# Layer-one features of edges kept as feature blocks, and loaded by the second-layer sweeps over edges

### What is the reference?

```python
def _sage_conv(h, src, dst, num_nodes, W_l, b, W_r):
    msg = h[src]
    agg = jax.ops.segment_sum(msg, dst, num_segments=num_nodes)
    deg = jax.ops.segment_sum(jnp.ones((src.shape[0],), h.dtype), dst, num_segments=num_nodes)
    agg = agg / jnp.maximum(deg, 1.0)[:, None]
    return agg @ W_l + b + h @ W_r            # h: the node's own features

def _gcn_layer(x, row, col, ew, W, b, n):     # row and col end with a loop of every node to itself
    deg = jax.ops.segment_sum(ew, col, num_segments=n)
    dis = jnp.where(deg > 0, jax.lax.rsqrt(jnp.maximum(deg, 1e-12)), 0.0)
    norm = dis[row] * ew * dis[col]
    msg = (x @ W)[row] * norm[:, None]
    return jax.ops.segment_sum(msg, col, num_segments=n) + b

x = _layernorm(x + message_layer(x, src, dst, edge_attr))
h = relu(_sage_conv(x, ...));  x = _layernorm(x + _sage_conv(h, ...))
h = relu(_gcn_layer(x, ...));  x = _layernorm(x + _gcn_layer(h, ...))
x = _layernorm(x + attention_layer(x, src, dst))
```

### What does the change do?

A hidden stage (1 or 3) stores its features as they lie, features on partitions, in addition to the rows. Stages 2 and 4 load this block as "tT" in place of the rows "tr", and the steps that turned the rows (on TensorE, and the copy on ScalarE in stage 2) are left out. The step times and phases of the message sweep and of all four edge sweeps are new, so that the order of steps on every engine changes; of these one list is shown.

```diff
+        own_features = {n: dram(f"own_features{n}", [EG * D, GR]) for n in (1, 3)}
...
+            own = own_features.get(stage if hidden else stage - 1)
...
-            ST = Steps(lanes, "stored", {1: ["h1"], 2: ["x2", "x2s"], 3: ["h2s"], 4: ["x3"]}[stage], 16)
+            ST = Steps(lanes, "stored", {1: ["h1T", "h1"], 2: ["x2", "x2s"], 3: ["h2sT", "h2s"], 4: ["x3"]}[stage], 16)
...
-                    sp.dma_start(tr[b][:], dram_rows(table[source], row)).then_inc(LD.sem[b], 16)
+                    if hidden:
+                        sp.dma_start(tr[b][:], dram_rows(table[source], row)).then_inc(LD.sem[b], 16)
+                    else:
+                        sp.dma_start(tT[b][:], own[bass.ds(k * (slots * D) + b * D, D), :]).then_inc(LD.sem[b], 16)
...
+                elif step == "features":
+                    if gcn:
+                        wait_alone(sp, *DV.done("h_scaled", k, b))
+                    else:
+                        wait_alone(sp, *AC.done("h", k, b))
+                    sp.dma_start(own[bass.ds(k * (slots * D) + b * D, D), :], yT[b][:]).then_inc(ST.sem[b], 16)
...
-                    if not gcn:
+                    if stage == 1:
                         pe.wait_ge(*AC.done("tT", k, b))
+                    elif stage == 2:
+                        pe.wait_ge(*LD.all(k, b))
...
-                    dve.wait_ge(*PE.done("tT", k, b))
-                    ins = nc.vector.tensor_tensor(v[b][:], ring.bank(me, "tT", b)[:], agg[b][:], ALU.add)
+                    if hidden:
+                        dve.wait_ge(*PE.done("tT", k, b))
+                        ins = nc.vector.tensor_tensor(v[b][:], ring.bank(me, "tT", b)[:], agg[b][:], ALU.add)
+                    else:
+                        dve.wait_ge(*LD.all(k, b))
+                        ins = nc.vector.tensor_tensor(v[b][:], tT[b][:], agg[b][:], ALU.add)
...
-            chain += [("pe", "tT", .5)]
-            chain += [("dve", "weighted", .9)] if gcn else [("act", "tT", .6)]
+            chain += [("pe", "tT", .5)] if hidden else []
+            chain += [("dve", "weighted", .9)] if gcn else [("act", "tT", .6)] if hidden else []
...
+                chain += [("sp", "features", 0)]
...
             sweep(timed(edge_stream(part, lanes[0:6], ring, 2), 0,
-                                 (1.91, 8, 0.5, 0.5, 0.47, 1.5, 0.77, 1.02, 0.85, 0.6, 1, 0.92, 0.7, 0.66, 1, 3)),
-                  timed(dense_stream(part, lanes[6:9], ring, dense_from[2], dense_shares[2]), 0,
...
+                                 (3, 8, 0.86, 1.49, 0.8, 1.07, 0.54, 0.77, 1, 1.3, 0.7, 0.77, 1, 3)),
+                  timed(dense_stream(part, lanes[6:9], ring, dense_from[2], dense_shares[2]), 0.496,
```

More of the change, by code:

```diff
@@ L1423, in edge_stream @@
             z, squares = tr, tT
-            PE = Steps(lanes, "pe_done", ["sT", "tT"] + {
+            PE = Steps(lanes, "pe_done", ["sT"] + (["tT"] if hidden else []) + {
                 1: ["h", "rows"], 2: ["o", "o_rows"], 3: ["h", "rows"], 4: ["o", "o_rows", "sums"]}[stage])
-            AC = Steps(lanes, "act_done", {1: ["tT", "h", "rows"], 2: ["tT", "o", "squares", "inv", "by_dis"], 3: ["h", "rows"],
+            AC = Steps(lanes, "act_done", {1: ["tT", "h", "rows"], 2: ["o", "squares", "inv", "by_dis"], 3: ["h", "rows"],
                                            4: ["o", "squares", "inv", "ln4_inv", "out"]}[stage])
@@ L1627, in edge_stream @@
                 "sT": ("dve", DV, "weighted" if gcn else "agg"),
-                "tT": ("dve", DV, "self") if gcn else ("act", AC, "tT"),
+                **({"tT": ("dve", DV, "self") if gcn else ("act", AC, "tT")} if hidden else {}),
                 **({"h": ("act", AC, "h"), "rows": ("act", AC, "rows")} if hidden else
@@ L1816, in build @@
             sweep(timed(message_stream(part, lanes[0:5], ring), 0,
-                                 (3.64, 8.47, 0.2, 0.71, 0.35, 0.29, 0.5, 2.4, 1.2, 1.2, 0.7, 1.97, 1.97, 0.7, 0.97, 1.06, 0.35,
+                                 (3.64, 8.47, 0.2, 0.71, 0.4, 0.32, 0.62, 2.4, 1.2, 1.2, 0.7, 1.97, 1.97, 0.7, 0.97, 1.06, 0.6,
                                   1.32, 1, 0.52, 0.5, 0.85, 0.86, 0.8, 1.76, 0.5, 0.68, 0.8, 3)),
                   timed(dense_stream(part, lanes[5:10], ring, dense_from[0], dense_shares[0]), 0.5,
[L1820 to L1824, removed]
+                                 (7.22, 1.05, 1, 0.75, 0.6, 1.15, 1.17, 0.84, 0.51, 1, 0.99, 0.9, 0.63, 0.76, 0.58, 0.8, 1, 0.9,
+                                  1.28, 1.23, 1.27, 0.52, 0.88, 0.81, 1.05, 0.36, 1.07, 0.82, 1.22, 2.4, 0.9, 0.89, 0.86, 0.57,
+                                  0.14, 1.62, 0.78, 0, 0.9, 3.8)),
+                  timed(src_found_stream(part, lanes[10:15]), 0.629,
+                                 (5.33, 5.49, 2.34)))
         with ExitStack() as part:
@@ L1867, in build @@
             sweep(timed(edge_stream(part, lanes[0:6], ring, 1), 0,
[L1868 to L1872, removed]
+                                 (5, 7.94, 0.53, 0.57, 2.12, 1.5, 0.55, 2, 0.7, 0.05, 0.86, 0.7, 2.8)),
+                  timed(dense_stream(part, lanes[6:10], ring, dense_from[1], dense_shares[1]), 0.967,
+                                 (6, 0.9, 0.93, 0.44, 0.6, 0.6, 1, 0.9, 0.97, 1.11, 1.52, 0.9, 1.2, 0.9, 0.9, 1, 1.17, 0.9, 1,
+                                  0.9, 1.79, 0.65, 1.12, 1, 0.9, 0.9, 1, 0.9, 1, 0.9, 0.9, 1.2, 0.41, 0.81, 0, 1.66, 1.15, 0,
+                                  0.78, 2.92)),
                   timed(rank_stream(part, lanes[10:15], 0, LO_CHUNKS, spare), 0,
-                                 (4, 0.55, 0.55, 0.55, 0.55, 0.81, 0.56, 1.81, 0.81, 1.76, 0.08, 0.22, 10)))
+                                 (4, 0.55, 0.55, 0.55, 0.55, 0.81, 0.81, 0.81, 0.81, 1.5, 0.3, 0.3, 10)))
         with ExitStack() as part:
@@ L1901, in build @@
             sweep(timed(edge_stream(part, lanes[0:6], ring, 2), 0,
-                                 (1.91, 8, 0.5, 0.5, 0.47, 1.5, 0.77, 1.02, 0.85, 0.6, 1, 0.92, 0.7, 0.66, 1, 3)),
-                  timed(dense_stream(part, lanes[6:9], ring, dense_from[2], dense_shares[2]), 0,
[L1904 to L1907, removed]
+                                 (3, 8, 0.86, 1.49, 0.8, 1.07, 0.54, 0.77, 1, 1.3, 0.7, 0.77, 1, 3)),
+                  timed(dense_stream(part, lanes[6:9], ring, dense_from[2], dense_shares[2]), 0.496,
+                                 (6, 0.9, 1, 0.48, 0.6, 0.6, 1, 0.9, 0.9, 0.95, 0.98, 0.9, 1, 0.9, 0.9, 1, 0.9, 0.9, 1, 0.9,
+                                  0.85, 0.9, 0.9, 1, 0.69, 0.9, 1, 0.9, 1, 0.9, 0.9, 1, 0.7, 1.36, 0, 0.9, 0.9, 0, 0.71, 3)),
+                  timed(hist_stream(part, lanes[10:15], 1, HI_CHUNKS), 0,
+                                 (4, 5.33, 1.53)))
         bin_bases(1, HI_CHUNKS)
@@ L1911, in build @@
             sweep(timed(edge_stream(part, lanes[0:6], ring, 3), 0,
[L1912 to L1916, removed]
+                                 (3.76, 9.25, 0.46, 0.4, 0.9, 1.57, 1.02, 0.57, 2.22, 0.7, 0.8, 0, 0.5, 0.39, 3)),
+                  timed(dense_stream(part, lanes[6:10], ring, dense_from[4], dense_shares[4]), 0.5,
+                                 (6, 0.9, 1, 0.4, 0.6, 0.6, 0.99, 0.9, 0.88, 1, 0.9, 0.9, 1, 0.9, 0.9, 1, 2.32, 0.9, 1, 0.9, 1,
+                                  0.9, 0.9, 1, 0.9, 0.9, 1.05, 0.9, 1, 0.9, 0.9, 1, 0.7, 1.53, 0, 0.9, 0.9, 0, 0.9, 3)),
                   timed(rank_stream(part, lanes[10:15], 1, HI_CHUNKS, spare), 0,
-                                 (4, 0.55, 0.55, 0.81, 1.04, 0.81, 0.84, 1.86, 0.3, 0.48, 10)))
+                                 (4, 0.55, 0.55, 0.81, 0.68, 0.81, 0.81, 1.5, 0.3, 0.3, 10)))
         with ExitStack() as part:
@@ L1986, in build @@
             sweep(timed(edge_stream(part, lanes[0:5], ring, 4), 0,
[L1987 to L1992, removed]
+                                 (5, 8, 0.49, 0.9, 1.5, 0.9, 0.8, 1, 0.76, 0.46, 1, 1.3, 0.54, 0.25, 0.74, 0.8, 0, 0.59, 0.69,
+                                  1, 0.81, 7)),
+                  timed(dense_stream(part, lanes[5:10], ring, dense_from[3], dense_shares[3], listed_rows=True), 0.72,
+                                 (6, 0.81, 1, 0.43, 0.6, 0.6, 1.41, 0.9, 0.83, 1, 2.4, 0.9, 1, 0.9, 1.59, 1.18, 2.32, 0.9, 1,
+                                  0.9, 0.94, 1.21, 0.9, 0.64, 1.41, 0.9, 1, 1.15, 1, 1.14, 0.69, 0.64, 0.7, 0.79, 0, 0.58, 0.5,
+                                  0.42, 1.04, 6, 3.81)))
         with ExitStack() as part:
```

### What does the profiler show before the change?

The page is one execution under the profiler, slowest core; times in us unless marked ns, Lnnn a source line. Parts: engine busy times, 40 slices in busy tenths (PEclk is TensorE's granted clock), DMA queues, the critical chain, the costliest instruction groups (busy, mean ns, idle before and its releaser), DMA issues. The chain is left out here.

```text
span 5253.9 us, 72046 instructions
## 1 busy us (share of the span) xinstructions
PE 4369.0 (83%) x14426; PEld 2244.0 (43%) x14426; DVE 3922.5 (75%) x8552; ACT 3121.6 (59%) x6420; POOL 3171.7 (60%) x2996
## 2 busy tenths in 40 slices
PE   3999979999995999958888688884999995776665
PEld 1444434444442444424443344432555553444443
DVE  4888858888886988957777899994777773555554
ACT  2777746666663666637777455552777773444443
POOL 3766645555552766643332566653777776777776
PEclk9999989999997999979999899997999997767766
DMA  3777854455543766647886677744655552222221
GB/s 75 167 162 167 169 114 101 99 103 103 102 93 82 156 152 150 140 93 190 205 206 153 153 174 176 170 105 104 162 160 157 157 158 77 53 55 54 55 54 42
DMA packets 1548381, 663.39 MB, mean 126 GB/s; under 512 B 1276482, under 2 KB 1367633, under 8 KB 1547950
## 3 DMA queue, kind: packets, MB, share of 16 engines
q1 hardware_dynamic: 1454302, 524.51, 44.0%
q0 software_dynamic: 93824, 136.24, 10.6%
HBM read 430.83 MB, written 235.44 MB: 127 GB/s over the span
## 5 line engine op out<-in xcount | busy, mean ns | idle before, releaser
L608 POOL DMA_INDIRECT edge_sr<-table,edge_s_idx x784 | 800.1, 1021 | 733.1 <-DMA edge_s_idx<-src_row 456.1
L636 PE MATMUL bank<-dense__hT,ones 128*128 128x512 f32 x1568 | 800.6, 604 | 32.7 <-ACT dense__hT L1195 31.5
L1198 ACT ACTIVATE dense__inv<-bank,eps 128x512 f32<-128x512 f32 x784 | 537.3, 686 | 291.9 <-PE bank L636 291.0
L1195 ACT ACTIVATE dense__hT<-dense__z 128x512 f32<-128x512 f32 x784 | 490.4, 625 | 274.9 <-DVE dense__z L1225 272.1
L613 POOL DMA_INDIRECT record<-rank_rec,rank_rank x392 | 434.8, 1109 | 343.5 <-DVE rank_rank L926 238.1
L1225 DVE SCALAR_TENSOR_TENSOR dense__z<-bank,centred_col,dense__xc 128x512 f32<-128x512 f32 x588 | 435.1, 741 | 261.7 <-PE bank L636 255.8
L636 PE MATMUL bank<-dense__xT,w_upd_x 128*128 128x512 f32 x392 | 220.3, 645 | 266.1 <-DVE dense__xT L1214 250.0
L636 PEld LDWEIGHTS bank<-dense__hT,ones 128*128 128x128 f32 x1568 | 279.4, 193 | 331.5 <-issue 255.9
L608 POOL DMA_INDIRECT msg_tr<-in_x_dram,msg_t_idx x196 | 186.7, 953 | 362.2 <-DMA msg_t_idx<-dst_gather_idx 261.8
L1192 ACT ACTIVATE dense__hT<-bank,c_sage_b 128x512 f32<-128x512 f32 x196 | 134.6, 687 | 352.5 <-PE bank L636 352.4
L608 POOL DMA_INDIRECT chain_xr<-in_x_dram,chain_idx x196 | 195.7, 998 | 159.0 <-DMA chain_idx<-src_gather_idx 110.0
(11 more groups left out here) (338 smaller groups left out, 11765.0 us busy)
## 6 DMA issues: line engine op xcount, KB each, us to landing
dense__xr<-in_x_dram SPq DMA_DIRECT2D x784, 64.0 KB
edge_tr<-table SPq DMA_DIRECT2D x196, 256.0 KB
edge_scale<-edge_rows SPq DMA_DIRECT2D x196, 256.0 KB
out_dram<-dense__xr SPq DMA_DIRECT2D x592, 64.0 KB
table<-chain_h SPq DMA_DIRECT2D x98, 256.0 KB
dense__free<-free_rows SPq DMA_DIRECT2D x196, 128.0 KB
edge_mask<-same_rows SPq DMA_DIRECT2D x196, 128.0 KB
table<-edge_tr SPq DMA_DIRECT2D x98, 256.0 KB
```

The lines of the kernel that those rows point to most:

```text
L608: pool.indirect_dma_start(out=rows_out, out_offset=None, in_=source, in_offset=bass.IndirectOffsetOnAxis(ap=idx[:, j:j + 1], axis=0)).then ...
L636: ins = nc.tensor.matmul(target[:], weight[:], xT[:], start=(n == 0), stop=(n == len(terms) - 1))
L1195: ins = nc.scalar.activation(hT[b][:], z[b][:], ACT.Square)
L1198: ins = nc.scalar.activation(inv[b][:], bank[:], ACT.Abs_reciprocal_sqrt, bias=eps[:], scale=1.0 / D)
```

### How long did it take before?

| what | before |
|---|---|
| median of three runs | 5258.61 us |
| the profiled execution's own time | 5255.62 us |
| span of its profile | 5253.9 us |
| granted TensorE clock over the span | 0.916 |
| TensorE (PE) busy | 4369.0 us, 83% |
| VectorE (DVE) busy | 3922.5 us, 75% |
| GpSimd (POOL) busy | 3171.7 us, 60% |
| ScalarE (ACT) busy | 3121.6 us, 59% |
| moved by DMA | 663.39 MB, 126 GB/s |

### What was expected?

Limits by sweep: TensorE nearly full in one, transfers in two, VectorE in three, GpSimd in four. Terms 5258.6 - 8 - 3 + 3 + 3 gave about 5254 us; predicted 5252, range 5222 to 5284.

### Did it help?

New time over old: 1.0128, so slower.

The changed kernel takes 5325.97 us, the median of four runs (5317.25 to 5329.55); the kernel before, 5256.07 us, the median over its four. The ratio is 1.0128, with a 95% interval of 1.0108 to 1.0148: 1.3% slower. The forecast was 5252 us, no change or slightly faster.

What follows compares the result with a forecast made beforehand.

Steps and rivals of the forecast that it cites:

- The new order: New order of the turns in the sweeps other than two and four: put at zero with a wide error.
- Sweep two gives back 8 of the 21.6 us of TensorE's turns: Sweep two: removing TensorE's turns of own rows, 21.6 us, gains only about 8 us because transfers are the limit.
- The load only changes its source: Loads in sweeps two and four: the source changes, the bytes stay the same; no cost was given.
- In sweep four the removed turns lie beside the GpSimd queue: Sweep four: the 21.6 us of turns lie beside GpSimd's queue; only its start and end profit, about 3 us.
- The extra stores cost sweeps one and three about 3 us each: Sweeps one and three: 49 more blocks of 256 KB stored in each cost about 3 us a sweep.
- The strongest way to the other side: Sweep three: extra store makes loads late, new order stalls full VectorE, some 25 us, so 5284 us; no separate chance given.

### Why was the prediction wrong?

The forecast was 5252 us, no change or slightly faster (its sum gave 5254); the kernel became 1.3% slower, 5326 us against 5256. Main cause: the second, third and fourth edge sweeps lost 90.9 us (40.2 + 10.8 + 39.9), and the first gave 29.1 back. The loss comes from three things to which the forecast gave no price. The new order of the steps alone cost the second sweep 28.5 us. SyncE's loop, which issues the transfers of a sweep, came to another place among its instructions, and in the second sweep each jump back to its start then stalls; under the old order, moving that loop won back 26.7 us. And in the fourth sweep more of GpSimd's transfers started under VectorE operations with two operands in SBUF: GpSimd was busy 641.7 us there and not 602.3, and reading one operand from PSUM again made the sweep 25.8 us shorter.

- **The new order: put at zero with a wide error for "the other sweeps", and without a term in sweeps two and four.** This step failed. The new order alone, with own rows loaded and turned as before, made the kernel 0.55% slower (0.38 to 0.72%): sweep one went from 677.7 to 650.0 us, sweep two from 581.5 to 610.0, sweep three from 699.0 to 720.8, sweep four from 813.8 to 824.4. For sweeps one and three the zero comes out nearly right in sum, but by luck: 27.7 us gained and 21.7 lost. In sweep two the trace shows a new wait: the order puts a dense group's next load straight behind the store that it waits for, and SyncE stands there 50.1 us, 19 times, before it issues more. All of SyncE's waits in the steady part of that sweep grew from 77.8 to 125.6 us, and TensorE's wait for the dense rows from 37.6 to 58.9. That this wait is the whole price is argued and not shown, and why the order helps sweep one was not taken apart.
- **Sweep two gives back 8 of the 21.6 us of TensorE's turns, as transfers are the limit.** The argument fits the trace, and the 8 us did not show. With the old order, and the loop moved so that its jump did not stall, sweep two took 580.6 us without the turns and 581.5 with them, which two readings of the same code can differ by too (up to 7 us). The DMA engines were busy 0.83 of the time in both, and TensorE's granted clock averaged 0.93 of its 2.4 GHz in place of 0.97, and for 166 matmuls less it was busy only 7.7 us less (338.8 in place of 346.5), where the 0.44 us of four turns would make it 18: part of what it no longer did came back in slower matmuls.
- **The load only changes its source.** True of the bytes, not of SyncE's program: with the new addresses, and one more store per edge group in sweeps one and three, its loops stand at other places among its instructions. This step failed too. With the new data flow alone (blocks stored and loaded, no turns of own rows, all steps in the order of before), each of the four jumps back to the start of sweep two's loop took 6.7 to 7.1 us against 1.2 to 1.9, with 18 instruction packets in 250 us against 5, and the sweep lost 25.8 us. Moving that loop by 160 places, with nothing else changed, brought the jumps to 0.8 to 2.0 us and the sweep to 580.6 us, which shows the cause under the old order. In the changed kernel the same four jumps took 7.4 to 8.6 us, 5.0 to 6.2 of them between the branch and SyncE's next instruction. With the order alone they took 4.3 to 5.3, of which only 0.2 behind the branch; the rest goes by in waits. The difference of the jumps is 12.5 us in sum, beside 11.7 between the two sweeps; that the loop's place is the cause of these 11.7 too was not tested by moving it. The Trainium skill's page "Runtime: NRT & Kernel Launch" (Instruction fetch mechanics) says that a taken branch out of the instructions held forces a fetch before execution goes on; the trace agrees, with three or four instruction packets at each slow jump of sweep two and none at a fast one.
- **In sweep four the removed turns lie beside the GpSimd queue, and about 3 us are gained.** Right that GpSimd sets the pace, wrong that the change cannot reach it: the term was -3 us and the sweep lost 39.9. The change moved an operand of a VectorE sum from PSUM to SBUF. Under the new order 120 of GpSimd's 580 transfers then took over 1.2 us in place of 59, all 120 started under VectorE operations that read two SBUF tiles, and GpSimd's busy time grew by 39.4 us. With that one operand read from PSUM again 71 transfers were long and the sweep took 827.9 us; with the new data flow under the old order, 61 and 816.5. The sum itself seldom holds a transfer (4 of the 120 started under it). So the operand acts by moving other VectorE operations and transfers against each other; how it does so was not taken apart. The new order alone cost this sweep 10.7 us in another way: fewer transfers were long (37), but GpSimd was idle 18.8 us longer. The Trainium skill's page "GPSIMD Engine Reference" (Specifications) says that GpSimd's SBUF interfaces are shared with VectorE and contend with instructions that have two SBUF inputs; the trace agrees, with a transfer of 2.23 us that ends 0.96 us behind a run of three such instructions.
- **The extra stores cost sweeps one and three about 3 us each.** With the stores and the old order sweep three took 704.0 and, with the loops moved, 708.4 us, 5 to 9 us more than before: a little more than forecast. Sweep one took 669.3 and 673.0 us, 4.7 to 8.4 us less. The four jumps of its loop fell from 3.0 to 3.2 us each to 0.7, about 10 us in sum, which may be the reason; but under the new order the same fall of the jumps, from 3.2 to 4.5 us each to 0.7, went with a sweep only 1.4 us shorter, so that is not shown.

The strongest way to the other side was named as late loads in sweep three, some 25 us. That sweep cost 10.8 us, and 21.7 with the order alone, without the extra store that was to make the loads late; the loss lay in sweeps two and four. The new data flow as such, under the old order and with sweep two's loop moved to where its jump is fast, makes the kernel 0.13% slower (0.03 to 0.22%), so it is no gain.

### What carries over to other kernels?

Before counting a removed step as time, look which resource is full in that stage: 21.6 us of TensorE's work in a stage with the DMA engines at 0.83 were worth 1 us, less than two readings of that stage differ by. A change that touches the issuing queue or the order of all engines is not neutral where that queue is waited for. Look whether a load now stands straight behind the store that it waits for, and read the gap at each jump back to a loop's start, and the instruction packets at that time, in both traces before blaming the data flow. Where GpSimd's transfers set the pace, compare their mean duration, not only their idle time, and look what VectorE reads while a long one runs.

### What did the runs show of the hardware that was not expected?

- SyncE's jump back to the start of the loop of sweep two took 0.8 to 2.0 us or 6.7 to 7.1 us for the same loop body under the same order, decided by where the body stands among SyncE's instructions alone (160 places apart). In sweep four, which GpSimd paces, the slow jump cost nothing: 815.5 us with it, 816.5 without.
- An indirect transfer of GpSimd that did not start under a VectorE operation with two SBUF operands took 0.94 to 1.03 us in sweep four of every kernel here. One that did took up to 2.24 us, and all that took over 1.2 us were of this kind. One operand more in SBUF cost 26 us a sweep under the new order of the steps (853.7 us against 827.9), while under the old order the whole data flow with that operand cost 2.8 us (816.5 against 813.8).
